# A gated long-convolution block with a two-expert layer: all Toeplitz rows kept in SBUF, gate rows and convolved rows kept in DRAM

## The edit

Sixteen blocks of Toeplitz rows have places of their own: six in front (`toep_front`, whose space later holds the split weights), eight in the middle, two late (in space that the first phase frees). Fourteen are loaded during the first phase; the two late ones are issued by ScalarE after it. x2 is stored to DRAM for each step of the first phase, by ScalarE's queue, and x2 and y are fetched for each step of the last phase. The raw weights are loaded after the convolution's seventh result is on its way, and split into high and low parts after the convolution's evictions. Four tiles take the convolution's results instead of two, and the modulation rows of the first phase have two buffers instead of one.

```diff
@@ -69,8 +69,9 @@
     NCG = P // CG
     HW = 3 * P
     QUAD = 4
-    EARLY, LATE = 8, 2
-    assert batch * QUAD == P and CG == 2 * QUAD and EARLY + LATE <= NCG <= 2 * EARLY + LATE
+    FRONT, MIDDLE, LATE = 6, 8, 2
+    STAGES = 4
+    assert batch * QUAD == P and CG == 2 * QUAD and FRONT + MIDDLE + LATE == NCG
     assert length == 2 * P and SEQ == 2 and ff % FFC == 0 and FW <= P
     sc, setup_w = setup_columns(batch, poles, length)
     wc, weights_w = weight_columns(hidden)
@@ -89,20 +90,16 @@
         bank = [ctx.enter_context(nc.psum_tensor(f"bank{i}", [P, 512], F32)) for i in range(8)]
         filt_dram = nc.dram_tensor("filter", [P, HW], F32)
         y_dram = nc.dram_tensor("convolved", [P, TOK], F32)
+        x2_dram = nc.dram_tensor("gate_rows", [P, TOK], F32)
...
         res = sb("res", [P, TOK])
-        x2T = sb("x2T", [P, TOK])
-        xv = sb("xv", [P, P * NT])
-        y_all = xv[:, :]
         toep_w = CG * 2 * P
-        y_stage = [sb(f"y_stage{i}", [P, 2 * length]) for i in range(2)]
+        stage = [sb(f"stage{i}", [P, GT]) for i in range(2)]
...
@@ -119,7 +116,10 @@
             def sb1(name, width, dt=F32):
                 return early.enter_context(nc.sbuf_tensor(name, [P, width], dt))
-            toep_early = sb1("toep_early", EARLY * toep_w)
+            toep_front = sb1("toep_front", FRONT * toep_w)
+            xv = sb1("xv", P * NT)
+            scratch = xv[:, :]
+            toep_middle = sb1("toep_middle", MIDDLE * toep_w)
             with ExitStack() as phase1_only:
                 def sb0(name, width, dt=F32):
                     return phase1_only.enter_context(nc.sbuf_tensor(name, [P, width], dt))
@@ -127,21 +127,29 @@
...
                 silu_c = sb0("silu_c", batch)
-                mod1 = sb0("mod1", SEQ * 2 * P)
+                mod1 = [sb0(f"mod1_{i}", SEQ * 2 * P) for i in range(2)]
                 hT = [sb0(f"hT{i}", GT) for i in range(2)]
                 hnorm, acc1, accv, xvT = (sb0(n, GT) for n in ("hnorm", "acc1", "accv", "xvT"))
             toep_late = sb1("toep_late", LATE * toep_w)
+            y_stage = stage + [sb1(f"stage{i}", GT) for i in range(2, STAGES)]
+
+        w_hi = sb("w_hi", [P, split_w], F32R)
+        w_lo = sb("w_lo", [P, split_w], F32R)
+        raw_t = sb("raw_t", [P, raw_w])
+        raw_sb = raw_t[:, :]
+        xin, y_now, x2_now = (sb(n, [P, GT]) for n in ("xin", "y_now", "x2_now"))
+        mod3 = sb("mod3", [P, SEQ * 3 * P])
+        assert 2 * split_w + raw_w + 3 * GT + SEQ * 3 * P <= FRONT * toep_w
...
@@ -157,48 +165,55 @@
...
-        win_sb = y_all[:, mod_at + (MOD + 11) * P:mod_at + (MOD + 14) * P]
-        raw_sb = x2T[:, TOK - raw_w:TOK]
-        wmod_sb = x2T[:, TOK - raw_w - 6 * P:TOK - raw_w]
+        mod_sb = scratch[0:batch, mod_at:mod_at + MOD * P]
...
+        wmod_sb = toep_front[:, wmod_at:]
...
-        def slot_of(cg):
-
-            return cg if cg < EARLY + LATE else cg - EARLY - LATE
-
         def toeplitz(cg):
-            t, at = (toep_early, slot_of(cg)) if slot_of(cg) < EARLY else (toep_late, slot_of(cg) - EARLY)
+            if cg < FRONT:
+                t, at = toep_front, cg
+            elif cg < FRONT + MIDDLE:
+                t, at = toep_middle, cg - FRONT
+            else:
+                t, at = toep_late, cg - FRONT - MIDDLE
             return t[:, at * toep_w:(at + 1) * toep_w].rearrange("p (c k) -> p c k", k=2 * P)
...
         x_tok = x.rearrange("(t p) c -> p t c", p=P)
+        def toeplitz_rows(cg):
+
+            src = filt_dram.ap()[ds(cg * CG, CG), 0:1]
+            return bass.AP(tensor=src.tensor, offset=src.offset, ap=[[1, P], [HW, CG], [1, 2 * P]])
+
...
@@ -268,8 +283,10 @@
         def fill_stage(engine, cg):
             engine.wait_ge(S["conv_mm"], cg + 1)
-            if cg >= 2:
-                engine.wait_ge(y_out[cg % 2], 16 * (cg // 2))
+            if cg < 2:
+                engine.wait_ge(x2_out[cg], 16 + 16 * NG // 2)
+            if cg >= STAGES:
+                engine.wait_ge(y_out[cg % STAGES], 16 * (cg // STAGES))
         BEFORE = 7
         MLP = 2 * FFC
@@ -342,11 +359,11 @@
...
             sp.dma_start(res3[:, 0:P1_LAG * TILES, :], x_tok[:, 0:P1_LAG * TILES, :]).then_inc(S["x_in0"], 16)
-            sp.dma_start(raw_sb, raw).then_inc(S["raw_in"], 16)
             sp.wait_ge(S["mod01_ready"], 1)
             sp.dma_start(mod_dram.ap()[:, 0:2 * P], mod_sb[:, 0:2 * P]).then_inc(S["mod01_out"], 16)
             sp.wait_ge(S["mod01_out"], 16)
-            sp.dma_start(mod1[:, :], mod_rows(0, 2, 0)).then_inc(S["mod1_in"], 16)
+            for s in range(2):
+                sp.dma_start(mod1[s][:, :], mod_rows(0, 2, s)).then_inc(mod1_in[s], 16)
...
@@ -355,64 +372,54 @@
...
             def load_mod1(s):
-                sp.wait_ge(S["h_s"], s)
-                sp.dma_start(mod1[:, :], mod_rows(0, 2, s)).then_inc(S["mod1_in"], 16)
+                sp.wait_ge(S["h_s"], s - 1)
+                sp.dma_start(mod1[s % 2][:, :], mod_rows(0, 2, s)).then_inc(mod1_in[s % 2], 16)
+
+            def load_toeplitz(cg):
+                sp.dma_start(toeplitz(cg), toeplitz_rows(cg)).then_inc(toep_in[cg], 16)
+
+            def store_y(cg):
+
+                sp.wait_ge(S["y_act" if cg % 2 == 0 else "y_dve"], cg // 2 + 1)
+                dst = y_dram.ap()[ds(cg * CG, CG), :].rearrange("(u q) (b t) -> (q b) u t", q=QUAD, t=length)
+                sp.dma_start(dst, y_stage[cg % STAGES][:, :].rearrange("p (u t) -> p u t", t=length)).then_inc(y_out[cg % STAGES], 16)
             load_x(P1_LAG, 2 * P1_LAG, "x_in1")
-            load_mod1(1)
+            load_mod1(2)
             load_x(2 * P1_LAG, NG, "x_in2")
-            load_mod1(2)
+            load_mod1(3)
             sp.dma_start(w_sb[:, :], weights).then_inc(S["w_in"], 16)
             sp.dma_start(l3_sb[:, :], l3w).then_inc(S["w_in"], 16)
-            load_mod1(3)
             sp.wait_ge(S["filt_d"], 1)
             sp.dma_start(filt_dram.ap(), filt_p).then_inc(S["filt_out"], 16)
             sp.wait_ge(S["filt_out"], 16)
-
-            def load_toeplitz(cg):
-
-                src = filt_dram.ap()[ds(cg * CG, CG), 0:1]
-                rows_of = bass.AP(tensor=src.tensor, offset=src.offset, ap=[[1, P], [HW, CG], [1, 2 * P]])
-                sp.dma_start(toeplitz(cg), rows_of).then_inc(toep_in[slot_of(cg)], 16)
-
-            def store_y(cg):
-
-                sp.wait_ge(S["y_act" if cg % 2 == 0 else "y_dve"], cg // 2 + 1)
-                dst = y_dram.ap()[ds(cg * CG, CG), :].rearrange("(u q) (b t) -> (q b) u t", q=QUAD, t=length)
-                sp.dma_start(dst, y_stage[cg % 2][:, :].rearrange("p (u t) -> p u t", t=length)).then_inc(y_out[cg % 2], 16)
-
-            for cg in range(EARLY):
-                load_mod1(P1_LAG + cg)
+            for s in range(P1_LAG, NG):
+                load_mod1(s)
+                load_toeplitz(s - P1_LAG + FRONT if s - P1_LAG < MIDDLE else s - P1_LAG - MIDDLE)
+            for cg in range(NG - P1_LAG - MIDDLE, FRONT):
                 load_toeplitz(cg)
-            with sp.Fori(P1_LAG + EARLY, NG) as s:
-                load_mod1(s)
-            sp.wait_ge(S["zx2_s"], NG)
-            sp.wait_ge(S["xv_s"], NG + 1)
-            for cg in range(EARLY, EARLY + LATE):
-                load_toeplitz(cg)
-
+
+            sp.wait_ge(S["conv_mm"], 1)
             for cg in range(NCG):
-                if cg + EARLY + LATE < NCG:
-                    sp.wait_ge(S["conv_mm"], cg + 1)
-                    load_toeplitz(cg + EARLY + LATE)
                 store_y(cg)
-
-            sp.wait_ge(S["conv_mm"], NCG)
-            sp.dma_start(xin3, x_tok[:, 0:TILES, :]).then_inc(S["xin_in"], 16)
-            sp.dma_start(mod3[:, :], mod_rows(2, 3, 0)).then_inc(S["mod3_in"], 16)
-            for i in range(2):
-                sp.wait_ge(y_out[i], 16 * NCG // 2)
-
-            def load_y(first, end, done):
-                sp.dma_start(y_all[:, first * GT:end * GT], y_dram.ap()[:, first * GT:end * GT]).then_inc(S[done], 16)
-
-            load_y(0, 1, "y_in0")
-            load_y(1, 3, "y_in1")
+                if cg == FRONT:
+                    sp.dma_start(raw_sb, raw).then_inc(S["raw_in"], 16)
+                    sp.dma_start(xin3, x_tok[:, 0:TILES, :]).then_inc(S["xin_in"], 16)
+                    sp.dma_start(mod3[:, :], mod_rows(2, 3, 0)).then_inc(S["mod3_in"], 16)
+                    for i in range(2):
+                        sp.wait_ge(x2_out[i], 16 + 16 * NG // 2)
+                    sp.dma_start(x2_now[:, :], x2_dram.ap()[:, 0:GT]).then_inc(S["x2_in"], 16)
+
+            for i in range(STAGES):
+                sp.wait_ge(y_out[i], 16 * NCG // STAGES)
+            sp.dma_start(y_now[:, :], y_dram.ap()[:, 0:GT]).then_inc(S["y_in"], 16)
             sp.dma_start(down_raw, downs).then_inc(S["down_in"], 16)
-            load_y(3, NG, "y_in2")
             def load(s):
+                sp.wait_ge(S["yx_s"], s + 1)
```

(114 more changed lines are left out.)

## What the kernel has to compute

```python
mod = silu(c) @ wmod                                 # six rows of 128 for each sequence
h = layernorm(x) * (1 + ca) + sa
z = rmsnorm(h, pre_norm_w) @ in_proj_w.T             # 3 x 128 channels
x2, x1, v = split(causal_conv_of_3_taps(z) + short_b)
xv = x1 * v
filt = sum(residues * exp(log_poles * t))            # 128 channels x 256 steps
y = (causal_convolution(xv, filt) + xv * D_skip) * x2
y = y @ out_proj_w.T + h
zm = rmsnorm(y, post_norm_w)
x = x + ga * (y + (gelu(zm @ l1_w.T) * (zm @ l2_w.T)) @ l3_w.T)
h = layernorm(x) * (1 + cb) + sb
x = x + gb * (expert_of_two(h) + shared_expert(h))   # relu layers, 128 -> 512 -> 128
```

## The kernel as it stood

| | |
|---|---|
| time, median of 3 runs | 678.28 us (677.72 to 680.19) |
| profiled execution: its own time, its span | 677.7 us, 675.9 us |
| first phase, to the last transpose's copy | 0 to about 150 us |
| convolution, to the last store's landing | about 150 to 198 us |
| last phase | about 204 us to the end |
| mean granted clock of TensorE | 0.967 |

### Its profile

One profiled execution on the slowest core, in us unless ns is written; L12 is line 12 of the kernel. 1 busy time (PEld: TensorE's weight loads), 2 busy tenths in 40 slices (PEclk: granted clock), 3 DMA queues, 4 the chain that ended last, 5 costly groups with the idle time before them and its releaser, 6 DMA issues.

```text
span 675.9 us, 11124 instructions
## 1 busy us (share of the span) xinstructions
PE 600.0 (89%) x3062; PEld 425.1 (63%) x3062; DVE 508.8 (75%) x1079; ACT 396.4 (59%) x913; POOL 230.9 (34%) x249
## 2 busy tenths in 40 slices
PE   1399999986634599999999999999999999999997
PEld 0144444444423477778777787777877778777775
DVE  4888788710012589898898988989889888898884
ACT  6266777850113157565576665767657666575655
POOL 1554554520002044341442414524245142451430
PEclk9999999998875799999999999999999999999999
DMA  7835561009856101101011110110100101101001
GB/s 223 233 102 160 170 197 52 31 10 347 282 181 264 40 0 40 32 26 52 16 39 31 39 39 17 38 44 26 39 29 25 54 16 39 31 23 54 16 0 31
DMA packets 50704, 52.15 MB, mean 77 GB/s; under 512 B 1840, under 2 KB 47744, under 8 KB 50432
## 3 DMA queue, kind: packets, MB, share of 16 engines
q1 hardware_dynamic: 50688, 51.95, 24.1%
HBM read 43.28 MB, written 8.67 MB: 77 GB/s over the span
## 4 chain that ended last, share of the span: by engine, by line
PE 68%; DMA 12%; DVE 10%; issue 4%; ACT 3%; POOL 1%; SPq 1%; DVEq 0%; ACTq 0%; POOLq 0%
PE bank L988 30%; PE bank L1006 19%; PE bank L1058 6%; DMA convolved<-y_stage 5%; PE bank L919 5%; DMA mod<-modulation 5%; PE bank L909 4%; PE bank L1023 2%; DVE res L650 2%; DVE hid L722 1%; DVE res L659 1%; DVE hid_lo L329 1%; DMA modulation<-xv 1%; DMA xv<-convolved 1%; PE bank L942 1%
## 5 line engine op out<-in xcount | busy, mean ns | idle before, releaser
L329 DVE TENSOR_TENSOR hid_lo<-hid,hid_hi 128x512 fp32r<-128x512 f32 x176 | 150.4, 861 | 26.2 <-ACT hid_hi L516 23.9
L515 ACT ACTIVATE hid<-bank,w_sb 128x512 f32<-128x512 f32 x112 | 76.8, 686 | 77.5 <-PE bank L988 71.7
L919 PE MATMUL bank<-hT,win_taps 128*128 128x512 f32 (+2 forms) x192 | 89.2, 601 | 0.0
L988 PE MATMUL bank<-h2T_hi,w_hi 128*128 128x512 f32 x208 | 86.3, 415 | 1.6 <-DVE h2T_lo L725 1.5
L988 PE MATMUL bank<-h2T_hi,w_lo 128*128 128x512 f32 x208 | 82.3, 396 | 0.0
L988 PE MATMUL bank<-h2T_lo,w_hi 128*128 128x512 f32 x208 | 82.3, 396 | 0.0
L1006 PE MATMUL bank<-hid_hi,w_down_hi 128*128 128x512 f32 x192 | 80.5, 419 | 1.0 <-DVE hid_lo L329 0.3
L821 POOL TENSOR_SCALAR rstd<-mv 128x4 f32<-128x4 f32 x32 | 7.3, 230 | 206.0 <-DVE mv L673 205.9
L821 POOL TENSOR_SCALAR rms<-sumsq 128x4 f32<-128x4 f32 x32 | 8.7, 273 | 197.9 <-ACT junk L524 184.9
L516 ACT ACTIVATE hid_hi<-bank,w_sb 128x512 fp32r<-128x512 f32 x112 | 76.3, 681 | 0.0
L1006 PE MATMUL bank<-hid_hi,w_down_lo 128*128 128x512 f32 x192 | 75.7, 394 | 0.0
(11 more groups left out here) (115 smaller groups left out, 1182.7 us busy)
## 6 DMA issues: line engine op xcount, KB each, us to landing
toep_early<-filter SPq DMA_DIRECT2D x14, 1024.0 KB, 6.9
mod<-modulation SPq DMA_DIRECT2D x16, 384.0 KB, 3.5
mod<-modulation SPq DMA_DIRECT2D x16, 256.0 KB, 3.8
convolved<-y_stage SPq DMA_DIRECT2D x16, 256.0 KB, 3.7
xin<-x SPq DMA_DIRECT2D x16, 256.0 KB, 2.8
out<-res SPq DMA_DIRECT2D x16, 256.0 KB, 2.3
xv<-convolved SPq DMA_DIRECT2D x1, 3328.0 KB, 15.2
toep_late<-filter SPq DMA_DIRECT2D x2, 1024.0 KB, 7.9
```

Source lines behind the costliest of these rows:

```text
L329: engine.tensor_tensor(ring(hid_lo, k), ring(hid, k), ring(hid_hi, k).bitcast(F32), ALU.subtract).then_inc(S["lo_pool" if k in LO_POOL els ...
L515: act.activation(ring(hid, k), UB[q % 4][:, :], ACT.Relu, bias=bias)
L919: i = pe.matmul(by_sequence(dst[:, :])[:, :, lag:], win_taps[:, at:at + P], by_sequence(h[:, :])[:, :, 0:length - lag], start=lag == 0, st ...
L988: i = pe.matmul(dst, w[:, column:column + width], x[:, :], start=first, stop=last)
```

## On the chip

Run time went down by 3.9%.

The changed kernel took 652.02 us (median of 4 runs, 651.67 to 652.41) beside 678.66 us for the kernel before on the same chip: a ratio of 0.9605, 95% interval 0.9586 to 0.9625. The profiled execution spans 650.0 us against 675.9 us.

A forecast was written before the change was run, and what follows sets the result against it. Stores and Toeplitz loads were taken to bound the convolution before, TensorE after. The sum was 678.3 - 22 (convolution stretch) + 1 (weight split) - 5 (first phase) + 1 (x2 stores) = 653 us, range 645 to 662.

The forecast's parts named there:

- bound by stores and by the loads mixed in among them: 148.6 to 204.0 us: two result tiles and six 1 MB Toeplitz loads; a store took 10.78 us beside loads, 2.15 alone.
- The stretch was to take 33 us: First phase's end to last phase's first product: TensorE paces with four tiles, 33 us instead of 55.4, 22 us gained.
- 22.4 us of matmuls: Convolution: 16 groups on TensorE, from five groups in 7.0 us at a granted clock of 0.96.
- 1.5 us for a slow clock: Start of the convolution: 1.5 us added for TensorE's slow clock.
- 3 us of stalls behind the two late loads: Convolution: 3 us added for stalls behind the two Toeplitz loads left, needed at group 14.
- a tail of 5.9 us: After the convolution's matmuls: an eviction of 0.7 us, a store of 2.2 us and a 256 KB load of 3 us.
- counted from 55.4 us: Length before the change, 148.6 to 204.0 us, against which the 33 us were set to give 22 us gained.
- The first phase was to gain 5 us less 1 us for the x2 stores: First phase: double buffering and later weights remove store and modulation waits, 5 us, though TensorE paces later steps at 6.87 us.
- The charge of 1 us: First phase: 1 us lost to the x2 stores that ScalarE issues.
- The weight split was charged 1 us: After the last evictions: a split of some 7 us runs beside the tail, charged 1 us.
- The last phase's fetches were to cost nothing: Last phase: fetches of y and x2 have most of a step to land, so no cost.
- The way to slower: First phase: x2 stores and Toeplitz loads delay each step by 2 us (32 us), about 686 us; chance of slower 0.03.

## Review

### Why the prediction was nearly right in its total, and where its steps were off

The main cause of the gain is the stretch from the first convolution matmul to the first product of the last phase, which shrank from 53.8 to 35.4 us, 18.4 of the 25.9 us that the span lost. Two parts of the change made most of it, and each was taken back alone in the changed kernel. With six Toeplitz loads issued among the stores again, four result tiles kept, the stretch took 46.7 us, 11.2 us more. With two result tiles again, the loads kept away, it took 43.5 us, 8.1 us more. They act on different limits: with six loads the DMA engines were 97% busy and moved 15.1 MB in the stretch; with two tiles they were 61% busy, moved 8.9 MB, and each store's latency stood in line. No run takes both back at once, and both runs have the raw weights' load in this stretch, which the kernel before had not; so what the tiles alone, or the absence of the loads alone, would bring to the kernel before is not shown.

Point by point:

- **The stage was said to be bound by stores and by the loads mixed in among them.** Right: putting six loads back cost 15.0 us of the kernel's time, 11.2 us of them in this stretch, and taking two tiles away 9.4 us, 8.1 us of them there.
- **The stretch was to take 33 us with four tiles covering the stores, so that TensorE paces it (22.4 us of matmuls, 1.5 us for a slow clock, 3 us of stalls behind the two late loads, and a tail of 5.9 us); it took 35.4.** This step failed in its path. TensorE did run its first 14 groups without a gap, in 18.8 us at full clock. But stores carried the chain from 4.2 us into the stretch on, and four tiles did not cover them: one store took 7.43 us beside the late Toeplitz loads, another 8.86 us behind the raw weights, x, modulation rows and x2, which the sum had left out. With most of the raw weights not loaded the second store took 5.66 us and the stretch 30.3 us. TensorE's last matmul ended 27.9 us after its first, where the sum has 26.9 us, but by luck: the slow clock did not come, the late loads landed some 5 us before TensorE came to them, and the stalls came from elsewhere, 3.22 us of them from an eviction that waited for the 8.86 us store. The last eviction then waited another 1.8 us for a store; from there on eviction, store and load took 0.70, 2.14 and 2.82 us, nearly the tail that was forecast. The gain was also counted from 55.4 us, which begins 1.5 us ahead of the first convolution matmul, while the 33 us begin with it; from 53.8 us they would have left 21 us to gain instead of 22.
- **The store's own cost.** A 256 KB store with little beside it took 2.14 us, before and after. At some 390 GB/s, which the DMA engines reached in the fullest slices of the convolution, 256 KB are an estimated 0.7 us; the other 1.4 us are then not data. The Trainium skill, "DMA: Bandwidth & Descriptors", section "Anatomy of one DMA — SWDGE (gpsimd) path", describes for transfers that GpSimd issues a constant cost that is mostly the wait for the write's receipt. This store is SyncE's; by that constant and that rate it would be an estimated 2.6 us, and the measured 2.14 us decides. What hides such a cost is more tiles in flight, and the run with two tiles shows the price without it.
- **ScalarE's queue is no way around SyncE's.** The two late loads were issued by ScalarE, and SyncE's first three stores still took 6.5 to 7.43 us while the DMA engines were 100% busy. The Trainium skill, "DMA: Bandwidth & Descriptors", section "Issuing engines are not separate DMA queues", says that transfers from all issuers share the 16 engines and interleave. The trace agrees: from 146.7 to 154.9 us ScalarE's queue moved 1.38 MB and SyncE's 1.28 MB.
- **The first phase was to gain 5 us less 1 us for the x2 stores; it gained 7.6.** The 5 us were a term too small. Three parts are read from the traces: the modulation store fell from 6.05 to 3.88 us with the raw weights out of its way (2.2 us), VectorE's first pass fell from 3.15 to 1.14 us once GpSimd's part of the weight split no longer ran beside it (2.0 us), which the forecast had not counted and no run tests by itself, and a 0.83 us and a 0.20 us split left VectorE's chain (1.0 us). The waits for modulation rows are shown by a run: with one buffer again, the first phase took 4.2 us longer from 40 us on, and the kernel 3.1 us more. These are more than 7.6 us together, so they must overlap in part; how is not shown. The charge of 1 us was about right: ScalarE's issue of the first x2 store stood on the chain for 0.80 us, and the others, 0.34 us each, cost nothing, with TensorE busy for 100.3 of the 102.5 us from 40 us on.
- **The weight split was charged 1 us; it cost nothing.** It ended at 176.7 us on GpSimd, before the last phase's first product began at 178.0 us.
- **The last phase's fetches were to cost nothing.** Right: 471.9 us before, 472.0 us after.
- **The way to slower**, each step of the first phase held up by the Toeplitz loads and x2 stores, did not come about: the DMA engines were 64% busy from 40 to 142.5 us, and TensorE's steps took 6.94 us in the mean, against 6.9 to 7.2 us in the late steps of the kernel before.

In the sum, 21 us forecast for the middle became 18.4, and 4 us for the first phase became 7.6: two misses of opposite sign, so that 653 us stood beside a measured 652 by luck.

### What to carry to other kernels

When a stage streams results out, check two limits apart: the bytes that its transfers move at the rate the engines reach, and the tiles in flight times one store's latency; here the DMA share of the stretch told which one held (97% with the extra loads, 61% with two tiles). Then look at what else is queued in the drain: the load of the raw weights, put "late and out of the way", stretched a store that the next evictions waited for from 5.66 to 8.86 us. Loads that have a single buffer and are issued only when it comes free stand on the chain even if they are small. A second buffer took about 4 us a step off the chain here, but each step shortened only from 7.4 to 6.9 us, as TensorE paced it then, and the gain was 3 to 4 us in all.

### What the runs showed of the hardware

The granted clock at the start of the convolution was not the same from trace to trace. In all six kernels TensorE had just stood idle for 1.44 us, run four transposes (0.63 us) and stood again for 0.77 or 0.78 us. In the kernel before, the mean clock of the next 3.8 us was then 0.55; in the changed one, that of the next 4.2 us was 1.00, as at the start in three of the four experiments. The run with one buffer of modulation rows had 0.71:

```profile
148.14:153.92 5.78, 5.78 (x104) 3.73 (x108) 0.69 (x1) 2.08 (x3) 0.00 (x0) 0.71 0.74 192
```

Its first 104 matmuls took 5.78 us where the changed kernel's took 4.18, yet its stretch to the first product of the last phase took 34.6 us, not longer than the changed kernel's 35.4, since stores carry the chain. So 1.6 us of slow clock at the start did not lengthen the stretch there. Over the whole stretch the mean clock was 0.79 in the kernel before, 0.87 in the changed one and 0.97 with most of the raw weights left out; it fell where TensorE ran little (0.58 from 167.27 to 175.16 us in the changed kernel).
